# The first x tiles of an attention + FFN kernel turned by TensorE, and the projection weights loaded by quadrants in long rows

## The edit

Wq, Wk and Wv are laid out in DRAM by quadrants, 512 x 2048, so that each of 128 partitions of a quadrant is one row of 8 KB; in SBUF a quadrant is a contiguous block too. x tiles 0 to 3 are turned by TensorE (16 matmuls of a 128x128 block against a 128x128 identity for a tile) into the PSUM banks PF, and ScalarE and VectorE copy two quarters each into XT; the other tiles are still turned by DMA. The four combinations of a weight each wait for the quadrants that they read, and groups 6 and 3 of units 0 and 1 wait for s2 and s4 apart. The statistics of tiles 2 and 3, the x combinations of group 1 and the fourth combination of Wk move in VectorE's program, and the loads of Wv no longer wait for the transposes.

```diff
-    wq_d = nc.dram_tensor("wq", [D, D], F32, kind="ExternalInput")
-    wk_d = nc.dram_tensor("wk", [D, D], F32, kind="ExternalInput")
-    wv_d = nc.dram_tensor("wv", [D, D], F32, kind="ExternalInput")
+    wq_d = nc.dram_tensor("wq", [512, 2048], F32, kind="ExternalInput")
+    wk_d = nc.dram_tensor("wk", [512, 2048], F32, kind="ExternalInput")
+    wv_d = nc.dram_tensor("wv", [512, 2048], F32, kind="ExternalInput")
...
-        return {"raw": raw, "11": raw[:, 0:4, 0:512], "12": raw[:, 4:8, 0:512],
-                "21": raw[:, 0:4, 512:1024], "22": raw[:, 4:8, 512:1024],
-                "s2": s2, "s3": s3, "s4": s4}
+        b11, b12, b21, b22 = [bvw(off + 4096 * i, 128, 2048)
+                              .rearrange("p (dc c) -> p dc c", c=512) for i in range(4)]
+        return {"raw": raw, "11": b11, "12": b12, "21": b21, "22": b22, "s2": s2, "s3": s3, "s4": s4}
...
         ldxA(0)
         ldxA(1)
+        sp.wait_ge(s_ap[0], 2)
         sp.dma_start(out=bkc[:], in_=bk_d.rearrange("(c p) -> p c", p=128),
                      allow_slow_non_contiguous=True).then_inc(s_bk, 16)
-        tpx(0)
-        tpx(1)
         ldxA(2)
         ldxA(3)
-        tpx(2)
+        xq_store(0)
         ldxA(4)
-        tpx(3)
         ldxA(5)
-        xq_store(0)
         for T in range(2 * NG):
             g = T // 2
             if T % 2 == 0 and T >= 2 and g + 1 < NG:
...
+
+        def evict_x(u):
+            for i in (0, 2):
+                act.wait_ge(s_tp, 4 * u + i + 1)
+                act.activation(XT[u // 2]["raw"][:, u % 2, 2 * i:2 * i + 2, :],
+                               PF[i // 2][:, 0:512].rearrange("p (dc t) -> p dc t", t=256),
+                               AF.Copy).then_inc(s_xeA, 1)
+
+        evict_x(0)
+        evict_x(1)
...
-                if T == 0 and k == 6:
+                if T == 1 and k == 0:
                     ln_rstd(2)
-                if T == 1 and k == 0:
                     ln_rstd(3)
+                if T == 1 and k in (3, 7):
+                    evict_x(2 + k // 4)
...
-        def wcombine_q(step):
-            W = WA
+        def wcombine(W, n, s_in, step):
             if step == 0:
-                dve.wait_ge(s_wq, 64)
-                c_wq[0] = mark(dve.tensor_tensor(W["s3"], W["11"], W["21"], ALU.subtract))
+                dve.wait_ge(s_in["11"], 64 if n == 2 else 16)
+                dve.wait_ge(s_in["21"], 64 if n == 2 else 16)
+                c_wq[n, 0] = mark(dve.tensor_tensor(W["s3"], W["11"], W["21"], ALU.subtract))
             elif step == 1:
-                dve.wait_ge(s_d, c_wq[0])
-                c_wq[1] = mark(dve.tensor_tensor(W["21"], W["21"], W["22"], ALU.add))
+                dve.wait_ge(s_in["22"], 64 if n == 2 else 16)
+                dve.wait_ge(s_d, c_wq[n, 0])
+                c_wq[n, 1] = mark(dve.tensor_tensor(W["21"], W["21"], W["22"], ALU.add))
             elif step == 2:
-                dve.wait_ge(s_d, c_wq[1])
-                dve.tensor_tensor(W["s2"], W["21"], W["11"], ALU.subtract).then_inc(s_wq2, 1)
+                dve.wait_ge(s_d, c_wq[n, 1])
+                dve.tensor_tensor(W["s2"], W["21"], W["11"], ALU.subtract).then_inc(s_ws2, 1)
             else:
-                dve.wait_ge(s_wq2, 1)
+                dve.wait_ge(s_in["12"], 64 if n == 2 else 16)
+                dve.wait_ge(s_ws2, n + 1)
                 dve.tensor_tensor(W["s4"], W["12"], W["s2"], ALU.subtract).then_inc(s_wc, 1)
 
-        def wcombine(W, s_in, order):
-
-            dve.wait_ge(s_in[order[0]], 16)
-            dve.wait_ge(s_in[order[1]], 16)
-            c3 = mark(dve.tensor_tensor(W["s3"], W["11"], W["21"], ALU.subtract))
-            dve.wait_ge(s_d, c3)
-            dve.wait_ge(s_in[order[2]], 16)
-            c1 = mark(dve.tensor_tensor(W["21"], W["21"], W["22"], ALU.add))
-            dve.wait_ge(s_d, c1)
-            c2 = mark(dve.tensor_tensor(W["s2"], W["21"], W["11"], ALU.subtract))
-            dve.wait_ge(s_d, c2)
-            dve.wait_ge(s_in[order[3]], 16)
-            dve.tensor_tensor(W["s4"], W["12"], W["s2"], ALU.subtract).then_inc(s_wc, 1)
+        IN_K = dict(zip(("11", "21", "22", "12"), s_wk))
+        IN_V = dict(zip(("11", "12", "21", "22"), s_wv))
+        IN_Q = {q: s_wq for q in ("11", "12", "21", "22")}
+
+        def evict_x(u):
+            for i in (1, 3):
+                dve.wait_ge(s_tp, 4 * u + i + 1)
+                dve.tensor_copy(XT[u // 2]["raw"][:, u % 2, 2 * i:2 * i + 2, :],
+                                PF[i // 2][:, 512:1024].rearrange("p (dc t) -> p dc t", t=256)
+                                ).then_inc(s_xeD, 1)
 
         def xcombine(g, step):
             X = XT[g % 2]
             if step == 0:
-                for b in range(2):
-                    dve.wait_ge(s_tx[b], 16 * (g + 1))
+                if g < 2:
+                    dve.wait_ge(s_xeA, 4 * (g + 1))
+                    dve.wait_ge(s_xeD, 4 * (g + 1))
+                else:
+                    for b in range(2):
+                        dve.wait_ge(s_tx[b], 16 * (g - 1))
...
-        wcombine(WA, s_wk, (0, 1, 2, 3))
+        evict_x(0)
+        for step in range(3):
+            wcombine(WA, 0, IN_K, step)
+        evict_x(1)
         for step in range(4):
             xcombine(0, step)
+        wcombine(WA, 0, IN_K, 3)
         dve.wait_ge(s_bk, 16)
         for T in range(2 * NG + 2):
             kind = unit_kind(T)
             for i in range(8):
-                if T == 0 and i in (2, 3):
-                    statsA(2, (2 * i - 4, 2 * i - 3))
-                if T == 0 and i == 4:
+                if T == 0 and i in (5, 6):
+                    statsA(2, (2 * i - 10, 2 * i - 9))
+                if T == 1 and i == 0:
                     ln_nmr(2)
-                if T == 0 and i >= 4:
-                    statsA(3, (i - 4,))
-                if T == 1 and i == 0:
+                    statsA(3, range(4))
                     ln_nmr(3)
-                    wcombine(WB, s_wv, (0, 2, 3, 1))
+                if T == 1 and i == 1:
+                    evict_x(2)
+                    for step in range(4):
+                        wcombine(WB, 1, IN_V, step)
+                if T == 1 and i == 4:
+                    evict_x(3)
...
-                if T % 2 == 1 and T // 2 + 1 < NG and 2 <= i < 6:
-                    xcombine(T // 2 + 1, i - 2)
+                if T % 2 == 1 and T // 2 + 1 < NG and (4 <= i < 8 if T == 1 else 2 <= i < 6):
+                    xcombine(T // 2 + 1, i - 4 if T == 1 else i - 2)
...
-                    pe.wait_ge(s_tx[0], 16)
-                    pe.wait_ge(s_tx[1], 16)
+                    pe.wait_ge(s_xeA, 2)
+                    pe.wait_ge(s_xeD, 2)
...
-                if T in (0, 1):
-                    pe.wait_ge(s_wc, T + 1)
-                if T == 2 * NG:
-                    pe.wait_ge(s_wq2, 1)
+                if T in (0, 1, 2 * NG):
+                    pe.wait_ge(s_ws2, min(T + 1, 3))
...
-                if T == 2 * NG:
-                    pe.wait_ge(s_wc, 3)
+                if T in (0, 1, 2 * NG):
+                    pe.wait_ge(s_wc, min(T + 1, 3))
...
+        def transpose_x(u):
+            pe.wait_ge(s_ap[u % 2], 2 * (u // 2 + 1))
+            if u >= 1:
+                pe.wait_ge(s_xeA, 2 * u)
+                pe.wait_ge(s_xeD, 2 * u)
+            for i in range(4):
+                for dd in range(2):
+                    for t in range(2):
+                        o = (i % 2) * 512 + dd * 256 + t * 128
+                        i_t = pe.matmul(PF[i // 2][:, o:o + 128], xn_block(u, t)[:, 2 * i + dd, :],
+                                        ident[:, :], start=True, stop=True,
+                                        skip_group_check=True)
+                i_t.then_inc(s_tp, 1)
+
         pe.wait_ge(s_ms, 3)
+        pe.wait_ge(s_ident, 16)
+        transpose_x(0)
+        transpose_x(1)
         for T in range(T_END + 1):
             for k in range(16):
                 m = 4 * (T - 2) + k // 4
                 if T == 2 and k == 0:
                     pe.wait_ge(s_pconst, 16)
+                    pe.wait_ge(s_xeA, 8)
+                    pe.wait_ge(s_xeD, 8)
+                if T == 1 and k in (3, 7):
+                    transpose_x(2 + k // 4)
...
-        QUAD = (("11", 0, 0), ("21", 0, 512), ("22", 512, 512), ("12", 512, 0))
-        for i, (q, r, cc) in enumerate(QUAD):
-            pool.dma_start(out=WA[q], in_=wk_d[r:r + 512, cc:cc + 512]
-                           .rearrange("(dc p) c -> p dc c", p=128)).then_inc(s_wk[i], 16)
-
-        QUADV = (("11", 0, 0), ("12", 512, 0), ("21", 0, 512), ("22", 512, 512))
-        for i, (q, r, cc) in enumerate(QUADV):
+        def load_quad(W, w_d, q, done):
+            i = ("11", "12", "21", "22").index(q)
+            pool.dma_start(out=W[q], in_=w_d[128 * i:128 * i + 128, :]
+                           .rearrange("p (dc c) -> p dc c", c=512)).then_inc(done, 16)
+
```

(42 more changed lines are left out.)

## What the kernel has to compute

```python
# x: (8, 8192, 1024), one sequence per core; H = 16 heads of 64, 256 features
def attn(x):                       # x is layer-normed
    q, k, v = x @ Wq + bq, x @ Wk + bk, x @ Wv + bv          # 1024 x 1024 each
    q_prime, k_prime = exp(q @ wq_feat), exp(k @ wk_feat)    # by head
    D_inv = 1 / (einsum('bnhf,bhf->bnh', q_prime, k_prime.sum(1)) + 1e-06)
    context = einsum('bnhf,bnhd->bhfd', k_prime, v)
    return einsum('bnhf,bhfd,bnh->bnhd', q_prime, context, D_inv) @ Wproj + bproj
def ffn(x):                        # one of 8 experts for the whole sequence
    e = argmax(mean(x) @ Wr + br)
    return relu(x @ W1[e] + b1[e]) @ W2[e] + b2[e]
x = x + attn(layernorm(x)); x = x + ffn(layernorm(x))
```

## Baseline

| what | value |
|---|---|
| median of 3 runs | 2766.45 us (2765.17 to 2869.32) |
| profiled execution, its own time | 2766.39 us |
| its span, slowest of 8 cores | 2764.8 us (2756.3 to 2764.8) |
| TensorE (PE) busy over the span | 2652.3 us, 96% |
| VectorE (DVE) / ScalarE (ACT) / GpSimd (POOL) busy | 1552.1 / 1145.7 / 551.7 us |
| PE busy in the first of 40 slices | 3 tenths |
| PE in the chain that ended last | 93% |
| K quadrants' DMAs, median from issue to landing | 17.2 us |
| V quadrants' DMAs, median from issue to landing | 12.5 us |

### Its profile

How to read it: one execution, slowest core, us unless ns; L and a number is a source line. 1 busy time by engine, 2 the same in 40 slices (tenths; PEclk the granted TensorE clock), 3 DMA queues, 4 the chain that set the end, 5 groups by cost and what they waited for, 6 DMA issues and landing times.

```text
span 2764.8 us, 55444 instructions; the slowest of 8 cores (2756.3 to 2764.8 us)
## 1 busy us (share of the span) xinstructions
PE 2652.3 (96%) x18597; PEld 1431.7 (52%) x18850; DVE 1552.1 (56%) x3099; ACT 1145.7 (41%) x1605; POOL 551.7 (20%) x306
## 2 busy tenths in 40 slices
PE   3999999989999999879999999999999999999999
PEld 2666666666666666434444444444444444444444
DVE  5766666566777777755555545555643333333343
ACT  2677777776767667634444444444300000000000
POOL 2111111013454455521000000000022222211221
PEclk9999999999999999989999999999999999999999
DMA  9656565467887887886454244355955555555553
GB/s 200 190 156 153 155 155 154 109 133 205 226 226 224 230 230 217 211 180 144 122 137 115 92 115 122 98 128 128 228 166 163 171 177 183 183 175 172 160 170 131
DMA packets 349650, 458.51 MB, mean 166 GB/s; under 512 B 210352, under 2 KB 282304, under 8 KB 337088
## 3 DMA queue, kind: packets, MB, share of 16 engines
q1 hardware_dynamic: 327568, 395.41, 50.8%
q0 software_dynamic: 12592, 25.97, 6.5%
q10 hardware_dynamic: 9216, 33.56, 3.0%
HBM read 249.64 MB, written 180.36 MB: 156 GB/s over the span
## 4 chain that ended last, share of the span: by engine, by line
PE 93%; issue 2%; DVE 2%; DMA 2%; SPq 1%; ACT 1%; DVEq 0%; ACTq 0%; POOL 0%; POOLq 0%
PE pc L1411 12%; PE pc L1492 12%; PE pa L1492 10%; PE pc L1430 8%; PE pc L1537 6%; PE pf L1547 6%; PE pa L1537 6%; PE pf L1492 6%; PE pc L1547 6%; PE pc L1403 5%; PE pa L1547 4%; PE pf L1268 2%; PE pf L1314 2%; PE pa L1335 2%; PE pa L1292 2%; PE pa L1411 2%
## 5 line engine op out<-in xcount | busy, mean ns | idle before, releaser
L557 ACT ACTIVATE arena<-pf 128x1024 bf16<-128x1024 f32 x512 | 503.3, 1022 | 171.2 <-PE pf L1314 97.3
L1411 PE MATMUL pc<-arena 128*128 128x256 bf16 x3072 | 379.7, 274 | 36.9 <-DMA arena<-arena 33.2
L1492 PE MATMUL pc<-arena 128*128 128x512 bf16 x1507 | 381.4, 380 | 11.4 <-DMA arena<-w,idxh 9.7
L1411 PEld LDWEIGHTS pc<-arena 128*128 128x128 bf16 x3072 | 283.1, 98 | 97.8 <-issue 67.2
L1492 PE MATMUL pa<-arena 128*128 128x512 bf16 x1252 | 315.6, 380 | 2.7 <-ACT arena L685 1.0
L1710 POOL TENSOR_TENSOR arena<-arena,ctxT 128x1024 f32<-128x1024 f32 x64 | 150.2, 2368 | 602.6 <-DMA arena<-x1scr 592.4
L1492 PEld LDWEIGHTS pc<-arena 128*128 128x128 bf16 x1536 | 150.2, 98 | 192.1 <-issue 11.8
L1430 PE MATMUL pc<-arena 128*128 128x512 bf16 x962 | 232.6, 384 | 15.9 <-DMA arena<-arena 5.9
L1104 DVE SCALAR_TENSOR_TENSOR arena<-pf,arena 128x512 bf16<-128x512 f32 x192 | 132.7, 691 | 161.7 <-ACT arena L685 81.0
L1492 PEld LDWEIGHTS pa<-arena 128*128 128x128 bf16 x1280 | 125.3, 98 | 153.3 <-issue 3.3
L1492 PE MATMUL pf<-arena 128*128 128x512 bf16 x753 | 195.0, 379 | 0.8
(11 more groups left out here) (127 smaller groups left out, 3396.6 us busy)
## 6 DMA issues: line engine op xcount, KB each, us to landing
arena<-x SPq DMA_DIRECT2D x64, 1024.0 KB, 6.8
hscr<-arena SPq DMA_DIRECT2D x128, 512.0 KB, 3.3
arena<-hscr SPq DMA_DIRECT2D x64, 1024.0 KB, 7.9
x1scr<-arena SPq DMA_DIRECT2D x32, 1024.0 KB, 5.2
out<-arena ACTq DMA_DIRECT2D x64, 512.0 KB, 7.8
arena<-x1scr SPq DMA_DIRECT2D x31, 1024.0 KB, 12.4
xqscr<-arena SPq DMA_DIRECT2D x16, 1792.0 KB, 8.6
arena<-xqscr SPq DMA_DIRECT2D x16, 1792.0 KB, 11.6
```

Of the source, the lines that this page charges most:

```text
L557: act.activation(qk[f % 4], PF[f % 2][:, :], AF.Exp).then_inc(s_exp, 1)
L1411: i_m = pe.matmul(bank[:, jj * 256:(jj + 1) * 256], wt[:, dc, c:c + 128], xt[:, dc, :], start=(first and dc == 0 and jj == 0), stop=(dc == ...
L1492: i_m = pe.matmul(bank, wt[:, dc, :], mv[:, dc, :], start=(first and dc == 0), stop=(dc == 3), skip_group_check=True)
```

## Measured

About level: a run takes 0.19% more time than it did.

| | changed | before |
|---|---|---|
| median of 15 runs | 2771.57 us | 2767.45 us |
| lowest | 2769.82 us | 2764.07 us |
| ratio of mean times | 1.0019, 95% interval 1.001 to 1.0028 | |
| profiled execution, its own time | 2770.57 us | 2766.39 us |
| its span, slowest core (all cores) | 2769.0 us (2762.0 to 2769.0) | 2764.8 us (2756.3 to 2764.8) |

The account below looks back on a forecast made before the run. The prediction took the kernel as bound by TensorE, busy 96% of the span. Its terms, 8.3 + 1.5 - 2 - 1.5 - 0.5 = 5.8 us won, gave 2760.5 us, with 2753 to 2767 for 8 in 10.

Parts of the forecast that it names:

- TensorE starts 8.3 us earlier: Kernel start: transposes on TensorE instead of DMA let the first group start near 25 us instead of 33.23, winning 8.3 us.
- The x combinations are ready before the fourth group asks, and unit 0 is 1.5 us shorter: Unit 0: VectorE has three x combinations ready in time; fewer statistics ahead of evictions, which cost 2.9 us of waits, win 1.5.
- Unit 1 loses about 2 us by the V sums and 2 by transposes and combinations: Unit 1: group 6 waits some 2 us longer for V sums; transposes add 1.5 us, later x combinations about 0.5.
- Late quadrants: Unit 1, strongest opposite case: V quadrants issued beside four x loads land late, group 6 waits over 12 us; about 2771 us.
- The clock: Unit 1, same opposite case: during the long wait of group 6 the clock falls longer than in the 0.74 stretch.
- The transposes cost 1.5 us of TensorE in unit 1: Unit 1: transposes of x tiles 2 and 3 on TensorE add 1.5 us.
- The rest keeps what is won: The rest of the kernel is unchanged and keeps the 5.8 us won.

## Looking back

### Why the prediction was wrong

The prediction was 2760.5 us, between 2753 and 2767, with 5.8 us won. The kernel became about 4 us slower (2771.57 against 2767.45 us, ratio 1.0019).

**The main cause.** The earlier start was real, and it was spent before unit 2, because the work that TensorE waits for next did not come earlier with it. Of the 5.9 us won at the start, unit 0 (the first K unit) gave back 3.0 and unit 1 (the first V unit) 4.2, so unit 2 started 1.3 us later than before. In unit 1 the group that first reads a sum of V quadrants started at 58.7 us in the changed kernel and at 58.6 before, though the unit had started 2.9 us earlier. It waited for those sums, and they were late for two reasons, each hiding the other: VectorE took tile 3's statistics and tile 2's copies first, and the V quadrants landed 4.6 us later (54.5 us), because the store of x group 0 and the load of x tile 4 were now issued in front of them. With VectorE's and ScalarE's order put back alone unit 2 started 1.1 us earlier, with the two transfers held back alone 0.1 us later, with both 4.7 us earlier, at 68.9 us, and the mean core's span fell from 2765.7 to 2761.3 us.

**TensorE starts 8.3 us earlier: right in kind, too large.** It was 5.9 us on average of 8 cores, 31.8 to 25.9. The path was as said: ScalarE copied tile 0 out right after it had normalized tile 1. But I read the start of before from the slowest core (33.2, where the mean is 31.8), and I took x tile 1 to land as before. The long rows, which the sum left out, delayed it: with the weights' new layout alone in the kernel before it landed at 17.0 us instead of 12.4, and with rows of 2 KB put back in the changed kernel unit 0 started at 24.1 instead of 25.9.

**The x combinations are ready before the fourth group asks, and unit 0 is 1.5 us shorter: wrong, and the largest single miss.** Unit 0 became 3 us longer (17.8 to 20.9). VectorE had three sums of K quadrants in front of tile 1's copies, and the fourth group of matmuls waited 2.7 us for the fourth x combination. With one K sum moved ahead of tile 0's copies and that wait made one combination shorter, the fourth group started at 30.7 us instead of 32.7 and unit 0 was 18.3 us long, so 2.6 of the 3.0 us went with that queue. The later statistics did not pay: the eviction waits were 3.4 us against 2.9, and with the statistics put back unit 0 was 20.7 us long.

**Unit 1 loses about 2 us by the V sums and 2 by transposes and combinations: the total right partly by luck, one cause missed.** It lost 4.2 us, but 3.0 ahead of the group that reads the first V sum and 1.2 behind it, so one part was too small and the other too large. The sum had priced VectorE's order alone. Late quadrants were named as what could turn the outcome, but blamed on four x loads issued beside them; it was the store and x tile 4 that did it, since holding those two back brought the last quadrant from 54.5 to 44.4 us. The clock made no difference there: the first eight matmuls after that wait took 3.57 us in both kernels.

**The transposes cost 1.5 us of TensorE in unit 1: about right.** A tile's 16 took 1.05 and 1.06 us there, 2.1 us for tiles 2 and 3. Tile 2's fell into time in which TensorE waited for the V sums anyway, so in the changed kernel about 1.1 us of it lengthened the unit.

**The rest keeps what is won: wrong by 2.3 us.** Units 2 to 31 took 507.8 us instead of 505.5, and the rest of the kernel 0.9 us more. About 2 us of it are stops of about 1 us in units 20 and 30, with no wait in the profile. With unit 0's K sum and wait changed as told above, and the same transposes, the stretch took 505.9 us, so it is no fixed price of the transposes. Sixty-four extra matmuls in the kernel before did not bring it either (505.7). The cause is open.

**What would have worked.** With VectorE's and ScalarE's order, the two transfers and the 2 KB rows put back, and the transposes on TensorE kept (with the quadrants' place in SBUF and their separate waits), the ratio was 0.9989 (0.9978 to 1.0) and the mean span 2759.2 against 2762.5 us. That is a little over half of what was forecast, so turning the first tiles on TensorE did pay. Unit 0 was still 20.3 us long there; the shorter way to its fourth group was not measured on top.

### What to carry to other kernels

When a change lets an engine start earlier, list what it waits for next, by issue queue as well as by engine: a queue that a slow instruction had held back now sends its other transfers early, into the transfers that the next stage needs. When a wait has two possible causes, undo each alone and both together; here VectorE's order alone gave 1.1 us, the held-back transfers alone -0.1, and both 4.7. And take the starting point of a sum from the mean of the cores, not from the slowest.

### What the runs showed of the hardware

Longer rows did not make the weights come much faster, but changed who waits. In the kernel before, 8 KB rows instead of 2 KB (and the quadrants' new place in SBUF with them) brought the last K quadrant from 24.9 to 24.0 us and pushed x tile 1, on another queue, from 12.4 to 17.0 us. In the changed kernel, with the store in front, 2 KB rows brought x tile 1 from 14.2 to 12.3 us and pushed the last V quadrant from 54.5 to 61.3 us. The Trainium skill, DMA: Bandwidth & Descriptors, section "Queues, rings and completion order", says that each engine takes turns between its queues by the packet, not by the byte. By that rule the queue with the larger packets gets the larger share, and the runs agree in direction. Up to 24.5 us the profile counts 2112 packets for 2.10 MB of weights in the kernel before, about 1 KB each, and 576 for the same bytes with 8 KB rows, most of them 4 KB, while the x loads' packets had 4 KB in both. The larger packets of weights went with an x tile 1 that came 4.6 us later, and the smaller ones in the changed kernel with a last V quadrant that came 6.8 us later.

TensorE turned a tile of 256 tokens in 1.86 us at the start and in 1.05 us in unit 1, and ScalarE and VectorE copied a quarter of it out in 0.60 and 0.69 us, where the DMA transposes of before had taken a median of 7.2 us from issue to landing.
